# A four-layer graph network on one core: the layer norm's last step on ScalarE, kept loads at other places, one inversion chain for two halves

## What was changed

Behind messages and convolutions VectorE computed `(x - mean) * rstd`, four instructions a half, and a later step applied the ReLU. Now VectorE computes `shift = -mean * rstd` in one small instruction a half, and ScalarE computes `Relu(rstd * x + shift)`, four instructions a half, with scale and bias per node; its later copy of the turned norm is a plain copy. The steps behind it move by some pieces on every engine. The two first kept loads go out in the second superchunk of the first pass instead of the first; the six others go out at every 16th piece from piece 13 of the second pass, instead of every 9th from piece 4. The chain that inverts the column sums runs once for both halves instead of once for each.

```diff
             def first_pass(s):
...
-                    if s == 0 and k in KEPT:
+                    if s == 1 and k in KEPT:
                         load_kept(KEPT.index(k))
...
-                    if p == 1 and (s * KT + k) % 9 == 4 and len(KEPT) + (s * KT + k) // 9 < SC * len(KEPT):
+                    if p == 1 and (s * KT + k) % 16 == 13 and len(KEPT) + (s * KT + k) // 16 < SC * len(KEPT):
                         eng.wait_ge(pieces_used, FIRST)
-                        load_kept(len(KEPT) + (s * KT + k) // 9)
+                        load_kept(len(KEPT) + (s * KT + k) // 16)
...
+            def norm_rows(direct):
+
+                def step(h, G, s):
+
+                    eng.wait_ge(shift_ready[h], G + 1)
+                    t0 = tile0(G, s, h)
+                    for q in range(TH):
+                        op = eng.activation(rows[:, h, q, :] if direct else h_next[:, t0 + q, :], xs[:, t0 + q, :],
+                                            ACT.Relu, bias=shift[:, h, q:q + 1], scale=rstd[:, h, q:q + 1])
+                    op.then_inc(normed[h], 1)
+                return step
+
             def copy_norm(h, G, s):
 
                 eng.wait_ge(norm_turned[h], G - SC + 1)
-                eng.activation(cols[:, h, :, :].rearrange("p q f -> p (q f)"), tail(h), ACT.Relu)\
+                eng.activation(cols[:, h, :, :].rearrange("p q f -> p (q f)"), tail(h), ACT.Copy)\
                    .then_inc(norm_t_copied[h], 1)
...
             def conv(d_inv, *more):
-                return lambda G, s: slots([(3, 4, copy_acc), (6, 14, relu_scaled(d_inv)), (15, 24, copy_norm), *more],
-                                          G, s)
+                return lambda G, s: slots([(3, 4, copy_acc), (6, 14, relu_scaled(d_inv)), (14, 22, norm_rows(True)),
+                                           (17, 25, copy_norm), *more], G, s)
 
             def conv_end(d_inv, *more):
-                return lambda G, s: slots([(3, 4, copy_acc), (6, 12, relu_scaled(d_inv)), (15, 21, copy_norm), *more],
-                                          G, s)
+                return lambda G, s: slots([(3, 4, copy_acc), (6, 12, relu_scaled(d_inv)), (13, 18, norm_rows(True)),
+                                           (16, 21, copy_norm), *more], G, s)
...
-                "message": lambda G, s: slots([(3, 3, copy_split)], G, s),
-                "message_end": lambda G, s: slots([(3, 3, copy_split), (16, 23, weighted_hi)], G, s),
-                "conv1": conv(d_inv1, (19, 28, scale_hw(False))),
-                "conv1_end": conv_end(d_inv1, (19, 25, scale_hw(True)), (20, 26, scaled_hi)),
+                "message": lambda G, s: slots([(3, 3, copy_split), (15, 21, norm_rows(False))], G, s),
+                "message_end": lambda G, s: slots([(3, 3, copy_split), (15, 21, norm_rows(True)), (16, 23, weighted_hi)],
+                                                  G, s),
+                "conv1": conv(d_inv1, (21, 30, scale_hw(False))),
+                "conv1_end": conv_end(d_inv1, (20, 25, scale_hw(True)), (21, 26, scaled_hi)),
...
             def invert_col_sums(h, G, s):
 
+                if h == 1:
+                    return
                 eng.wait_ge(pieces_used, (G + 1) * PER)
-                if h == 0 and s > 0:
+                if s > 0:
                     eng.wait_ge(split_summed, s)
-                eng.reciprocal(inv_raw[:, h, :], node_sums(s, h)).then_inc(inv_step[h], 1)
...
+                for half in range(2):
+                    op = eng.reciprocal(inv_raw[:, half, :], node_sums(s, half))
+                op.then_inc(inv_step, 1)
...
-            def norm_after(direct):
-
-                def step(h, G, s):
-                    eng.wait_ge(rstd_ready[h], norm_turn(G) + 1)
-                    t0 = tile0(G, s, h)
-                    to = None if direct else \
-                        (lambda q: h_next[:, bass.ds(t0 + q, 1), :].rearrange("p a f -> p (a f)"))
-                    norm_rows(h, xs[:, bass.ds(t0, TH), :], mean_var[:, h, :, 0], rstd[:, h, :], to)
-                return step
+            def shift_after(h, G, s):
+
+                eng.wait_ge(rstd_ready[h], norm_turn(G) + 1)
+                if G > 0:
+
+                    eng.wait_ge(normed[h], norm_turn(G))
+                eng.scalar_tensor_tensor(out=shift[:, h, :], in0=mean_var[:, h, :, 0], scalar=-1.0, in1=rstd[:, h, :],
+                                         op0=ALU.mult, op1=ALU.mult).then_inc(shift_ready[h], 1)
...
-            def message(direct, *more):
+            def message(*more):
                 return lambda G, s: slots([(6, 6, invert_col_sums), (9, 15, add_message), (10, 16, stats_after),
-                                           (11, 17, aggr_after), (13, 20, norm_after(direct)), *more], G, s)
+                                           (11, 17, aggr_after), (13, 19, shift_after), *more], G, s)
 
             def conv(*more):
                 return lambda G, s: slots([(7, 15, add_conv), (8, 16, stats_after), (9, 17, aggr_after),
-                                           (11, 20, norm_after(True)), *more], G, s)
+                                           (11, 19, shift_after), *more], G, s)
...
             def conv(first, second):
-                return lambda G, s: slots([(2, 10, first), (11, 20, turn_norm), (15, 24, second)], G, s)
+                return lambda G, s: slots([(2, 10, first), (13, 21, turn_norm), (17, 25, second)], G, s)
 
             def conv_end(first, second):
-                return lambda G, s: slots([(2, 8, first), (11, 17, turn_norm), (15, 21, second)], G, s)
+                return lambda G, s: slots([(2, 8, first), (13, 18, turn_norm), (16, 21, second)], G, s)
```

More of the change, by code:

```diff
@@ L82, in build @@
         rstd = sb("rstd", [P, 2, TH])
+        shift = sb("shift", [P, 2, TH])
         minus_half = sb("minus_half", [P, 2 * TH])
@@ L173, in build @@
         rstd_ready = sems("rstd_ready", 2)
+        shift_ready = sems("shift_ready", 2)
         normed = sems("normed", 2)
         x_updated = sems("x_updated", 2)
-        inv_step = sems("inv_step", 2)
+        inv_step = sem("inv_step")
         turned = sems("turned", 2)
@@ L572, in norm_aggr @@
                     eng.wait_ge(rstd_ready[h], o)
+                if o > HALVES // 2:
+                    eng.wait_ge(normed[h], o)
                 eng.wait_ge(aggr_done[h], o + 1)
@@ L575, in norm_aggr, with norm_rows @@
                    .then_inc(var_ready[h], 1)
-            def norm_rows(h, src, mean, scale, to=None):
+            def norm_rows(h, src, mean, scale):
                 for q in range(TH):
-                    op = eng.tensor_scalar(rows[:, h, q, :] if to is None else to(q), src[:, q, :], mean[:, q:q + 1], scale[:, q:q + 1],
+                    op = eng.tensor_scalar(rows[:, h, q, :], src[:, q, :], mean[:, q:q + 1], scale[:, q:q + 1],
                                            ALU.subtract, ALU.mult)
@@ L657, in invert_col_sums @@
             def invert_col_sums(h, G, s):
+                if h == 1:
+                    return
                 eng.wait_ge(pieces_used, (G + 1) * PER)
-                if h == 0 and s > 0:
+                if s > 0:
                     eng.wait_ge(split_summed, s)
-                eng.reciprocal(inv_raw[:, h, :], node_sums(s, h)).then_inc(inv_step[h], 1)
[L663 to L671, removed]
+                for half in range(2):
+                    op = eng.reciprocal(inv_raw[:, half, :], node_sums(s, half))
+                op.then_inc(inv_step, 1)
+                raw, cap, fin, deg = (t[:, :, :].rearrange("p h q -> p (h q)") for t in (inv_raw, inv_cap, inv_fin, inv_deg))
+                eng.wait_ge(inv_step, 4 * G + 1)
+                eng.tensor_scalar(cap, raw, 3.4028234e38, -3.4028234e38, ALU.min, ALU.max).then_inc(inv_step, 1)
+                eng.wait_ge(inv_step, 4 * G + 2)
+                eng.tensor_tensor(fin, raw, cap, ALU.is_equal).then_inc(inv_step, 1)
+                eng.wait_ge(inv_step, 4 * G + 3)
+                eng.tensor_tensor(deg, fin, cap, ALU.mult).then_inc(inv_step, 1)
             def add_message(h, G, s):
-                eng.wait_ge(inv_step[h], 4 * G + 4)
+                eng.wait_ge(inv_step, 4 * G + 4)
                 t0 = tile0(G, s, h)
@@ L778, in mlp @@
                 return lambda G, s: slots([(5, 9, split_rows(0)), (12, 15, split_rows(1)), *more], G, s)
-            def message(direct, *more):
+            def message(*more):
                 return lambda G, s: slots([(6, 6, invert_col_sums), (9, 15, add_message), (10, 16, stats_after),
-                                           (11, 17, aggr_after), (13, 20, norm_after(direct)), *more], G, s)
+                                           (11, 17, aggr_after), (13, 19, shift_after), *more], G, s)
             def conv(*more):
                 return lambda G, s: slots([(7, 15, add_conv), (8, 16, stats_after), (9, 17, aggr_after),
-                                           (11, 20, norm_after(True)), *more], G, s)
```

(7 more changed lines are left out.)

## The program it belongs to

```python
h = jnp.maximum(_layernorm(x, axis=-1), 0.0)
x = x + _L0_gnn_ref(h, adj)      # (adj.T @ h) * inv_deg, inv_deg = 1/adj.sum(axis=0), inf -> 0
h = jnp.maximum(_layernorm(x, axis=-1), 0.0)
x = x + _L1_gnn_ref(h, adj, L1_gnn_weight)   # relu(D^-.5 (adj + I) D^-.5 @ h @ W)
h = jnp.maximum(_layernorm(x, axis=-1), 0.0)
x = x + _L2_gnn_ref(h, adj, L2_gnn_W, L2_gnn_b)   # relu(D^-.5 (adj + I) D^-.5 @ (h @ W.T + b))
h = jnp.maximum(_layernorm(x, axis=-1), 0.0)
x = x + _L3_gnn_ref(h, ...)      # rounds of v = mlp(adj @ u), u = mlp(adj @ v)
return x
```

## Where the time went without the edit

| | before |
|---|---|
| time, median of 3 runs | 1587.58 us (1587.24 to 1587.69) |
| profiled execution: time | 1587.52 us |
| its span | 1585.7 us |
| TensorE busy | 1567.7 us, 99% |
| VectorE busy | 1356.6 us, 86% |
| ScalarE busy | 1232.6 us, 78% |
| GpSimd busy | 129.5 us, 8% |
| HBM read | 514.40 MB, 326 GB/s over the span |
| granted TensorE clock, mean | 1.00 |

### Its profile

The page is one execution under the profiler, slowest core; times in us unless marked ns, Lnnn a source line. Parts: engine busy times, 40 slices in busy tenths (PEclk is TensorE's granted clock), DMA queues, the critical chain, the costliest instruction groups (busy, mean ns, idle before and its releaser), DMA issues.

```text
span 1585.7 us, 22896 instructions
## 1 busy us (share of the span) xinstructions
PE 1567.7 (99%) x7991; PEld 1335.1 (84%) x7991; DVE 1356.6 (86%) x1785; ACT 1232.6 (78%) x1616; POOL 129.5 (8%) x121
## 2 busy tenths in 40 slices
PE   7999999999999999999999999999999999999998
PEld 7999996888888888888888888888888888888886
DVE  5477779999999999988988888888898888988886
ACT  7766767778877787778887788887787877887775
POOL 2200131220602202000000000000000000000000
PEclk9999999999999999999999999999999999999999
DMA  9999979999899999999999999999999999999994
GB/s 367 341 324 312 313 276 409 356 326 341 293 344 333 314 348 330 339 328 324 329 335 327 322 333 324 332 332 326 324 324 333 329 334 322 327 327 328 350 353 136
DMA packets 149589, 518.03 MB, mean 327 GB/s; under 512 B 16208, under 2 KB 24400, under 8 KB 149472
## 3 DMA queue, kind: packets, MB, share of 16 engines
q1 hardware_dynamic: 141072, 512.03, 91.4%
q10 hardware_dynamic: 7920, 3.93, 0.8%
q0 software_dynamic: 480, 0.59, 0.1%
HBM read 514.40 MB, written 2.10 MB: 326 GB/s over the span
## 4 chain that ended last, share of the span: by engine, by line
PE 95%; DVE 3%; issue 1%; DMA 1%; ACT 0%; POOL 0%; SPq 0%; DVEq 0%; ACTq 0%; POOLq 0%
PE ps L946 25%; PE ps L933 24%; PE ps L936 24%; PE ps L902 11%; PE ps L1031 2%; DVE lo L653 2%; PE ps L1014 1%; PE ps L1013 1%; PE ps L1012 1%; PE ps L909 1%; PE ps L911 1%; PE ps L914 1%; PE ps L996 0%; DVE rows L580 0%; PE ps L975 0%
## 5 line engine op out<-in xcount | busy, mean ns | idle before, releaser
L653 DVE TENSOR_TENSOR lo<-ring,hi 128x1024 fp32r<-128x1024 f32 x840 | 1003.3, 1228 | 133.4 <-ACT hi L417 105.3
L417 ACT ACTIVATE hi<-ring 128x1024 fp32r<-128x1024 f32 x840 | 825.6, 1055 | 37.0 <-POOL ring L863 18.8
L933 PE MATMUL ps<-hi,h_lo 128*128 128x512 f32 x1792 | 560.3, 394 | 0.7 <-ACT hi L417 0.7
L946 PE MATMUL ps<-lo,h_hi 128*128 128x512 f32 x1792 | 554.1, 390 | 2.8 <-DVE lo L653 2.2
L936 PE MATMUL ps<-hi,h_hi 128*128 128x512 f32 x1792 | 552.6, 390 | 0.0
L946 PEld LDWEIGHTS ps<-lo,h_hi 128*128 128x128 f32 x1792 | 334.4, 188 | 78.9 <-DVE lo L653 10.1
L936 PEld LDWEIGHTS ps<-hi,h_hi 128*128 128x128 f32 x1792 | 336.4, 188 | 70.9
L933 PEld LDWEIGHTS ps<-hi,h_lo 128*128 128x128 f32 x1792 | 329.9, 188 | 64.7 <-ACT hi L417 1.1
L902 PE MATMUL ps<-kept,ring 128*128 128x129 f32 x1472 | 181.8, 277 | 8.9 <-ACT kept L362 8.9
L902 PEld LDWEIGHTS ps<-kept,ring 128*128 128x128 f32 x1472 | 179.4, 193 | 8.9 <-issue 8.9
L496 ACT ACTIVATE rows<-ps,mb 128x512 f32<-128x512 f32 x120 | 82.7, 690 | 132.7 <-PE ps L946 75.7
(11 more groups left out here) (99 smaller groups left out, 771.9 us busy)
## 6 DMA issues: line engine op xcount, KB each, us to landing
ring<-in_adj_t SPq DMA_DIRECT2D x840, 512.0 KB, 5.2
ring<-in_adj SPq DMA_DIRECT2D x128, 512.0 KB, 5.2
kept<-in_adj_t SPq DMA_DIRECT2D x8, 512.0 KB, 8.4
out<-xs ACTq DMA_DIRECT2D x8, 256.0 KB, 4.8
xs<-in_x ACTq DMA_DIRECT2D x7, 256.0 KB, 11.5
xs<-in_x SPq DMA_DIRECT2D x1, 256.0 KB, 3.6
mw<-in_L_gnn_uv_W POOLq DMA_DIRECT2D x3, 64.0 KB, 5.4
h_next<-in_L_gnn_vu_W POOLq DMA_DIRECT2D x2, 64.0 KB, 5.5
```

The lines of the kernel that those rows point to most:

```text
L417: eng.activation(hi[:, k % HI, :], piece_source(k, s, G), ACT.Copy).then_inc(hi_ready, 1)
L653: eng.tensor_tensor(lo[:, k % LO, :], piece_source(k, s, G), hi[:, k % HI, :].bitcast(F32), ALU.subtract).then_inc(lo_ready, 1)
L933: eng.matmul(acc(s % 2, h), b[:, k, :], hi[:, k % HI, h * BANK:(h + 1) * BANK], start=first, stop=False)
L946: op = eng.matmul(acc(s % 2, h), a[:, k, :], lo[:, k % LO, h * BANK:(h + 1) * BANK], start=False, stop=last)
```

## Timing with the edit

Change in run time: -0.32%.

| | before | after |
|---|---|---|
| time, median of 7 runs | 1587.51 us (1587.07 to 1587.69) | 1582.47 us (1581.81 to 1583.13) |
| ratio, 95% interval | | 0.9968 [0.9959, 0.9977] |
| span of the profiled execution | 1585.7 us | 1580.7 us |
| VectorE busy | 1356.6 us | 1334.0 us |
| ScalarE busy | 1232.6 us | 1267.2 us |

What follows compares the result with a forecast made beforehand. The prediction took TensorE to bound the kernel. Its terms, 3 + 1 us at the border, 0.7 us at two later places, less 0.7 us of ScalarE stalls, gave 4.0 us, so 1583.6 us, between 1580.5 and 1586.5.

Steps and rivals of the forecast that it cites:

- the largest place: Border between first and second pass: 3 of TensorE's 3.24 us idle there gained, and about 1 us more.
- 1 hidden: At the border of the first two passes: about 1 us more gain, an estimate, from idle time hidden in "busy".
- the late loads: Start of second pass: nine streamed loads go out behind the first kept load at 227.82 us; TensorE later awaits arriving data.
- two later places: 400 to 450 and 600 to 650 us: VectorE's lighter load gains 0.7 of TensorE's 1.23 us idle.
- ScalarE's new work: ScalarE takes 96 normalising instructions at about 0.39 us, 3.1 us a superchunk; 0.7 us of new stalls charged.
- the worst case that the forecast named: ScalarE's four normalisings hold back rounded pieces in all eight convolution superchunks, 0.6 us each: 1590.4 us; slower had chance 0.06.

## Looking back

### Why the prediction held, and which of its sizes were off

The forecast was 1583.6 us, with a range of 1580.5 to 1586.5; the kernel took 1582.47 us, for 1587.51 before. The direction and the main cause were right. The sizes of two terms were off and partly cancelled, and for the largest place the forecast named one cause where there were two; that it came within 1.2 us is in part luck.

**The main cause is one wait at the wrong place in a queue.** The queue that issues the loads of the matrix works in order. Before, the first kept load of the second pass stood behind only four of the ring's ten loads (start, us, queue, work), and it waits until the whole first pass is used, here to 227.82 us:

```profile
213.06 5.25 SPq L335 DMA_DIRECT2D ring<-in_adj_t  x4
227.82 0.33 SPq L303 DMA_DIRECT2D kept<-in_adj_t  x1
```

The next six ring loads need only buffers that come free with the last pieces of the first pass, one after the other, but they all waited with it. The DMA engines show it: this is the table by stretches of the kernel before (stretch, length, busy us of TensorE, its weight loads, VectorE, ScalarE, GpSimd, then the granted clock, the busy share of the DMA engines and GB/s):

```profile
220.00:230.00 10.00, 10.00 (x73) 9.57 (x72) 6.60 (x14) 4.28 (x5) 3.31 (x5) 1.00 0.28 95
230.00:240.00 10.00, 9.22 (x42) 6.48 (x41) 4.63 (x8) 4.67 (x5) 3.56 (x4) 1.00 1.01 391
240.00:250.00 10.00, 8.84 (x36) 5.99 (x34) 9.79 (x25) 8.21 (x9) 1.04 (x1) 1.00 1.03 413
```

The engines moved 95 GB/s just where the second pass's pieces should have come in, then 391 and 413 GB/s, late, while TensorE did 42 and 36 matmuls in 10 us. After:

```profile
220.00:230.00 10.00, 10.00 (x73) 9.57 (x72) 6.60 (x14) 6.11 (x9) 6.16 (x9) 1.00 0.96 334
230.00:240.00 10.00, 10.00 (x51) 8.40 (x50) 9.90 (x18) 7.67 (x9) 0.33 (x1) 1.00 0.99 373
240.00:250.00 10.00, 10.00 (x46) 8.28 (x45) 9.87 (x22) 6.92 (x13) 1.96 (x1) 1.00 1.03 411
```

With nothing changed but that one load moved from piece 4 to piece 12, the kernel took 1582.88 us, ratio 0.9972 [0.9961, 0.9983]; with all six later loads moved and the rest as before, 1583.03 us, 0.9971 [0.9961, 0.9981]; with the layer norm and the inversion chain changed and the six later loads left where they were, 1587.07 us, 0.9998 [0.9989, 1.0007]. The whole change gives 0.9968 [0.9959, 0.9977], so by the times the places of the loads alone explain it; what the rest adds to them, 1583.03 to 1582.47 us, lies within these intervals. The steps below go by single traces, where a smaller effect can be seen.

**Step by step.**

1. *TensorE bounds the kernel, and the border of the first two passes is the largest place.* Right. The first superchunk of the second pass, timed from its first product to that of the next superchunk, went from 51.96 to 46.00 us, more than the whole gain.

2. *That place is worth 4 us: 3 seen as idle time, 1 hidden.* Too small: it gave 5.97 us, and with nothing but the six later loads moved 4.64. The idle time of the matmul row was read as most of the loss. A matmul's end is modelled, so a row of matmuls that start late, one by one, still looks almost busy. The weight loads show the loss better: from 210 to 300 us they gained 5.19 us, the matmul row 2.84. The Trainium skill says under "Perfetto Trace Analysis", section "Identifying the Most-Contended Engine", that matmul busy time is a poor measure of how close TensorE is to its limit, and names the busy share of the weight loads among the better ones. The trace agrees, with these two numbers.

3. *All of the border's loss belongs to the late loads, behind which TensorE runs at the pace of arriving data.* This step failed. In the kernel before only pieces 4 and 5 waited for data: ScalarE's rounded piece `hi` ended 0.14 and 0.05 us before TensorE took it up. For pieces 8 to 21 `hi` was ready 2.07 us or more ahead, and VectorE, busy 9.79 of the 10 us from 240 to 250 us, set the pace: in pieces 6 to 21 TensorE started the last products of eleven of the sixteen pieces within 0.2 us of the end of VectorE's `lo`. It took 27.3 us from piece 6 to piece 22 or 1.70 us a piece, where the undisturbed pieces behind took 1.36. In two parts, split at the start of piece 6, that superchunk took (us):

| | before | norm and chain changed alone | six later loads moved alone | whole change |
|---|---|---|---|---|
| its start to the start of piece 6 | 11.04 | 9.98 | 9.19 | 9.19 |
| from there to the next superchunk | 40.92 | 39.58 | 38.13 | 36.81 |

With the loads at their old places TensorE stood 1.85 us behind at piece 6, and lost 2.79 us more behind it, where VectorE's work was the same in both kernels: the late loads had taken away the lead with which VectorE could have met its extra work. At piece 6 its `lo` was done 2.90 us before TensorE used it with the loads moved, and only 0.16 us with them at their old places, a difference of 2.74 us. VectorE's lighter load, which the forecast had put at nothing there, gave the last 1.32 us.

Behind the start of piece 6 the two parts of the change add up: 2.79 and 1.34 us alone, 4.11 us together. Ahead of it they overlap: either alone removes some of the same 1.85 us, which is why 4.64 and 2.40 us alone come to 5.97 together, 1.07 less than their sum. What norm and chain gained there, 1.06 us, is not shown to be theirs: the chain stands behind piece 6 and the first normalising behind piece 11, so neither had run. What the two traces show there is that GpSimd's addition of the identity to piece 5 took 1.25 us in the kernel before and 0.46 us with norm and chain changed. With one trace of each kernel it stays open whether that comes with the change.

4. *VectorE's lighter load gains 0.7 us at two later places, where the matmul row was idle for 0.71 us of 400 to 450 and 0.52 us of 600 to 650 us.* About right: the two superchunks in which those stretches mainly lie (fourth of the second and of the third pass) fell by 0.31 and 0.54 us, and by 0.28 and 0.54 us with norm and chain changed alone.

5. *ScalarE's new work costs 0.7 us in new stalls.* Too small. Four of the eight superchunks behind the first of the second pass, up to the first of the fourth pass, became longer by over 0.05 us: the second and third of the second pass by 0.97 and 0.27 us, the second and third of the third by 0.60 and 0.06, 1.90 us together. Of the worst case that the forecast named, rounded pieces held back by 0.6 us in each of eight superchunks, the size came in two, but by another way. ScalarE's busy time was about as forecast, 42.51 of 50 us from 400 to 450 us for "about 42": the instruction takes 0.49 us and was priced at 0.39, but neighbours overlap, and four in a row took 1.65 us, for 1.56 by that price. What was missing is that TensorE, which turns the normalised rows, now waits for ScalarE. Its weight loads' waits from the second superchunk of the second pass to the end of the third pass, before (281 to 660 us) and after (275 to 660 us):

```profile
PEld ps L946 <- DVE lo L653: 2.2, 8, 0.6
PEld ps L982 <- DVE rows L580: 1.8, 2, 1.0
```

```profile
PEld ps L1001 <- ACT rows L443: 2.9, 5, 0.8
PEld ps L965 <- DVE lo L671: 2.5, 6, 0.8
```

In the timeline of the kernel after, two of these waits stand in the superchunk that lost 0.97 us (start, us, engine, work, idle time before it and who ended it):

```profile
294.93 0.66 PE L1001 MATMUL ps<-ident,rows 128*128 128x128 f32 x4 [0.29 <-ACT rows L443]
...
308.15 0.66 PE L1001 MATMUL ps<-ident,rows 128*128 128x128 f32 x4 [0.24 <-ACT rows L443]
```

A turning of four blocks lengthened the distance between the pieces around it by 0.57 and 0.47 us in that superchunk before, and by 0.97 and 0.93 us after, which is 0.86 of the 0.97 us. In the two superchunks that lost 0.27 and 0.60 us the turnings account in the same way for 0.17 and 0.47 us. The change also moved these steps to other pieces; no run separates that from ScalarE's longer work, and which edit would remove these waits was not tried. A rounded piece was held back at the border itself: in the first superchunk of the second pass the last ten pieces took 14.19 us for 13.65 before, and VectorE waited up to 1.3 us there for ScalarE's `hi`, which it had not done in the kernel before.

6. *The sum.* Forecast: 3 + 1 + 0.7 - 0.7 = 4.0 us. By the starts of the superchunks: 5.97 us at the border, 1.00 us of later superchunks that became shorter, less 1.94 us of later ones that became longer (the 1.90 above and 0.04 in the first of the fourth pass), 5.03 us. The border was 1.97 us too small, the later gain 0.30 us and ScalarE's cost 1.24 us, and they partly cancelled.

How VectorE's gain at the border divides between norm and chain was not tried. Its own rows there became 2.5 us shorter: two normalisings of 1.11 us gave way to two products of 0.15 us, and the chain's span fell from 1.45 us (eight instructions from 239.37 us) to 0.85 us (five from 234.74 us). Beside the moved loads TensorE gained 1.89 us of that from piece 6 to piece 22 and gave 0.57 us back behind it.

### What to carry to other kernels

A load that has to wait for a late event belongs behind all loads of its queue whose buffers come free earlier; a queue in order makes everything behind it wait too, and the place of one load in that order was worth 4.6 us here (1587.47 to 1582.88). A late start can cost more than its own length where a second engine lives on its lead: here 1.85 us of delay by piece 6 became 4.64 us at the end of the superchunk. So look at the engine that feeds the bottleneck before putting the whole of a stall down to one cause. Work moved from a full engine to an emptier one gains only where the full one set the pace, and it is given back wherever the bottleneck waits for the moved result: with norm and chain changed alone, 2.40 us were gained in one superchunk and 1.3 us lost in the eight behind it.

### What the runs showed of the hardware

An ACTIVATE over 128 x 128 fp32 with a scale and a bias that are both read per partition took 490 ns into `rows` and 482 ns into `h_next`; with a scale per partition alone the same shape took 391 ns as a copy and, in the kernel before, 390 ns as a ReLU, so the second operand cost about 0.10 us each time, a quarter of the instruction. The Trainium skill has this under "ScalarE: Activation LUTs", section "What ACT_TABLE_LOAD costs": each per-partition pointer operand adds about 93 ns. The trace agrees, with 91 to 99 ns.

Denser reads behind the border did not slow the kernel: with one load moved the engines brought 391 GB/s from 250 to 300 us, with all six moved 356 GB/s, and the first superchunk of the second pass took 47.34 and 47.32 us.
